# Four attentions with gated experts in turns on one core: a bias sum given another destination, and the third attention's queries made at the end of the quantised layer

## The edit

1. Attention 1: the sum of scores and bias goes to `pT`, into the buffer that the exponentials will fill, instead of back to PSUM. ScalarE takes the exponential from `pT` to `pT`. TensorE's wait of an attention 1 slot, two slots behind an exp slot, is for the sum (`biased`) and no longer for the exponential. The wait for the value matmuls that free a buffer moves from ScalarE to VectorE.
2. Attention 2: projection, copy and split of the queries leave the attention's own stage. They stand at the end of the group's quantised layer, one stage before: the projection on TensorE at due 52, into bank 5; the copy on ScalarE at due 53, into `ex[:, 0]`; the split on VectorE at due 54, with `ex[:, 1]` for the rest. The 12 stack DMAs stay where they were in SP's order, and wait also for the last scores of the attention before.

```diff
+        qf_ahead = ex[:, 0, :]
...
@@ tensor, attention
-                pe.wait_ge(*of("xT_ready", i, 7, n_T(LN_OF_ATT[a])))
-                pe.matmul(bank(3), W[L + "wq"][:], xT[s][:], start=True, stop=True).then_inc(sem("q_ps"), 1)
+                if a < 2:
+                    pe.wait_ge(*of("xT_ready", i, 7, n_T(LN_OF_ATT[a])))
+                    pe.matmul(bank(3), W[L + "wq"][:], xT[s][:], start=True, stop=True).then_inc(sem("q_ps"), 1)
...
-                    if k >= 2:
+                    if k >= 2 and a == 1 and slots[k - 2][0] == "exp":
+                        pe.wait_ge(sem("biased"), 2 * NK * i + slots[k - 2][1] + 1)
+                    elif k >= 2:
                         pe.wait_ge(*slot_read(m, slots[k - 2]))
@@ tensor, bit_layer, behind next_T(i, 1)
+                yield OVER[1] + 5.0
+                pe.wait_ge(*of("xT_ready", i, 7, n_T(LN_OF_ATT[2])))
+                pe.matmul(bank(5), W["l2_wq"][:], xT[i % 2][:], start=True, stop=True).then_inc(sem("q_ps"), 1)
@@ scalar, attention, exp slot
                         if a == 1:
                             act.wait_ge(sem("biased"), 2 * NK * i + v + 1)
+                            scores = pT[:, v % NPB, :]
                         else:
                             act.wait_ge(*upto("s2", m, v + 1))
-                        if v >= NPB:
-                            act.wait_ge(*upto("pv", m, v // 2 - 1))
-                        scores = ps[:, sl:sl + 2, :].rearrange("p n k -> p (n k)")
+                            if v >= NPB:
+                                act.wait_ge(*upto("pv", m, v // 2 - 1))
+                            scores = ps[:, sl:sl + 2, :].rearrange("p n k -> p (n k)")
@@ scalar, bit_layer, behind norm_T
+                yield OVER[1] + 6.0
+                act.wait_ge(*upto("q_ps", place(i, 2), 1))
+                act.activation(qf_ahead, bank(5), ACT.Copy, scale=SC).then_inc(sem("qf"), 1)
@@ vector
+            def query_parts(m, src, rest):
+                dve.wait_ge(*upto("qf", m, 1))
+                if m:
+                    dve.wait_ge(sem("q_stack"), 16 * HP * NSEG * m)
+                step(dve.tensor_copy(qp[:, 0, :], src))
+                step(dve.tensor_tensor(rest, src, qp[:, 0, :], ALU.subtract))
+                step(dve.tensor_copy(qp[:, 1, :], rest))
+                dve.tensor_tensor(qp[:, 2, :], rest, qp[:, 1, :], ALU.subtract).then_inc(sem("qp"), 1)
...
+                if a < 2:
+                    query_parts(m, qf[:], rest_a)
@@ vector, add_bias
-                    dve.tensor_tensor(both, both, full, ALU.add).then_inc(sem("biased"), 1)
+                    if v >= NPB:
+                        dve.wait_ge(*upto("pv", m, v // 2 - 1))
+                    to = pT[:, v % NPB, :].rearrange("p (g t k) -> p g t k", g=HP, t=2)
+                    dve.tensor_tensor(to, both, full, ALU.add).then_inc(sem("biased"), 1)
@@ vector, bit_layer, behind next_norm(i, 1)
+                yield OVER[1] + 7.0
+                query_parts(place(i, 2), qf_ahead, ex[:, 1, :])
@@ sync, attention, behind the wait for qp
+                if m:
+                    sp.wait_ge(*upto("s2", m - 1, 2 * NK))
```

More of the change, by code:

```diff
@@ L1009, in attention @@
                     yield 2.0
-                act.wait_ge(*upto("q_ps", m, 1))
-                if a == 1:
-                    ins = act.activation(qf[:], bank(3), ACT.Identity, bias=q_bias[:], scale=SC)
-                else:
-                    ins = act.activation(qf[:], bank(3), ACT.Copy if a else ACT.Relu, scale=SC)
-                ins.then_inc(sem("qf"), 1)
+                if a < 2:
+                    act.wait_ge(*upto("q_ps", m, 1))
+                    if a == 1:
+                        ins = act.activation(qf[:], bank(3), ACT.Identity, bias=q_bias[:], scale=SC)
+                    else:
+                        ins = act.activation(qf[:], bank(3), ACT.Relu, scale=SC)
+                    ins.then_inc(sem("qf"), 1)
                 if after is not None:
@@ L1271, in attention @@
                     yield 3.0
-                dve.wait_ge(*upto("qf", m, 1))
-                step(dve.tensor_copy(qp[:, 0, :], qf[:]))
-                step(dve.tensor_tensor(rest_a, qf[:], qp[:, 0, :], ALU.subtract))
-                step(dve.tensor_copy(qp[:, 1, :], rest_a))
-                dve.tensor_tensor(qp[:, 2, :], rest_a, qp[:, 1, :], ALU.subtract).then_inc(sem("qp"), 1)
+                if a < 2:
+                    query_parts(m, qf[:], rest_a)
                 yield 10.5 if a == 0 else 5.0
```

## The computation

```
x = x + tanh(g_xattn[n]) * attention_n(layernorm(x), context)
x = x + tanh(g_ffn[n])   * layer_n(layernorm(x))
```

```
scores = q . k / sqrt(8) + adj, masked      (attention 1)
scores = q . k / sqrt(8), masked            (attention 2; q = layernorm(x) @ wq)
out    = softmax(scores) . v
```

## Baseline

| | |
|---|---|
| median of 3 runs | 1885.97 us (1884.64 to 1895.82) |
| the profiled execution | 1888.9 us |
| its span in the trace | 1886.9 us |
| busy in the span: TensorE, VectorE, ScalarE, GpSimd | 72%, 52%, 40%, 21% |
| mean granted TensorE clock | 0.82 of full speed |

### Its profile

How to read it: one execution, slowest core, us unless ns; L and a number is a source line. 1 busy time by engine, 2 the same in 40 slices (tenths; PEclk the granted TensorE clock), 3 DMA queues, 4 the chain that set the end, 5 groups by cost and what they waited for, 6 DMA issues and landing times.

```text
span 1886.9 us, 21154 instructions
## 1 busy us (share of the span) xinstructions
PE 1367.3 (72%) x7836; PEld 668.9 (35%) x7836; DVE 989.7 (52%) x2268; ACT 756.1 (40%) x1106; POOL 398.3 (21%) x462
## 2 busy tenths in 40 slices
PE   3568979865758797867577797976575779785756
PEld 2324545441313344532212455544131334452111
DVE  2447546656664444452642764765666444345342
ACT  0035644421414153236367563443141415224635
POOL 4415021122111000015424502211211100001424
PEclk9668989877658798958669998998765989796959
DMA  8202132121010100013422312210101010002221
GB/s 260 62 18 62 46 70 55 35 51 17 16 19 19 17 1 1 1 23 95 67 63 51 68 47 62 52 46 17 18 18 17 19 17 2 1 0 43 70 64 59
DMA packets 49221, 78.57 MB, mean 42 GB/s; under 512 B 15056, under 2 KB 34272, under 8 KB 48496
## 3 DMA queue, kind: packets, MB, share of 16 engines
q0 software_dynamic: 18752, 34.69, 7.7%
q1 hardware_dynamic: 25616, 25.25, 6.7%
q10 hardware_dynamic: 4752, 17.30, 3.1%
HBM read 52.63 MB, written 2.10 MB: 29 GB/s over the span
## 4 chain that ended last, share of the span: by engine, by line
PE 50%; DVE 23%; issue 9%; ACT 8%; DMA 5%; POOL 3%; SPq 1%; ACTq 0%; POOLq 0%; DVEq 0%
PE ps L771 6%; DVE nm L1294 5%; PE ps L638 5%; PE ps L787 5%; PE ps L587 4%; PE ps L879 3%; PE ps L935 3%; PE ps L869 3%; PE ps L924 3%; PE ps L881 3%; PE ps L592 2%; ACT hT L1164 2%; DVE ps L1310 2%; PE ps L619 2%; DVE acc L1429 2%
## 5 line engine op out<-in xcount | busy, mean ns | idle before, releaser
L1294 DVE TENSOR_REDUCE nm<-ps 128x4 f32<-128x1024 f32 x192 | 230.9, 1221 | 127.8 <-PE ps L592 126.9
L1045 ACT ACTIVATE pT<-ps 128x1024 f32<-128x1024 f32 x192 | 194.1, 1027 | 149.2 <-DVE ps L1310 99.0
L1164 ACT ACTIVATE hT<-ps,w_l_b 128x512 f32<-128x512 f32 x256 | 158.9, 685 | 102.5 <-PE ps L924 100.1
L358 POOL TENSOR_TENSOR rstd<-vare,mhalf 128x4 f32<-128x4 f32 x40 | 41.0, 1025 | 719.6 <-DVE vare L1234 618.7
L771 PEld LDWEIGHTS ps<-l_ring,hT 128*128 128x128 f32 x1152 | 154.9, 206 | 89.5 <-issue 88.5
L771 PE MATMUL ps<-l_ring,hT 128*128 128x128 f32 x1152 | 160.4, 292 | 34.2 <-DVE acc L1429 31.3
L1499 DVE SCALAR_TENSOR_TENSOR hT<-ex,rl 128x512 f32<-128x512 f32 x144 | 108.5, 763 | 132.6 <-ACT rl L1097 112.5
L787 PE MATMUL ps<-xT,l_ring 128*128 128x512 f32 x288 | 163.0, 656 | 17.7 <-DMA l_ring<-in_l_wio 9.7
L924 PE MATMUL ps<-ex,w1s 96*128 96x512 bf16 x256 | 106.3, 457 | 62.4 <-ACT hT L1164 43.8
L405 POOL DMA_DIRECT2D kS<-kp x144 | 81.2, 572 | 324.5 <-PE ps L619 324.2
L1096 ACT ACTIVATE ex<-ps,l_exp_bias 128x512 f32<-128x512 f32 x144 | 99.1, 688 | 115.3 <-PE ps L787 114.4
(11 more groups left out here) (258 smaller groups left out, 2078.8 us busy)
## 6 DMA issues: line engine op xcount, KB each, us to landing
l_ring<-in_l_wio ACTq DMA_DIRECT2D x33, 512.0 KB, 3.7
gate<-f_gate_rows POOLq DMA_DIRECT2D x64, 256.0 KB, 3.8
kS<-kp POOLq DMA_DIRECT2D x144, 64.0 KB, 3.6
qS<-qp SPq DMA_DIRECT2D x144, 64.0 KB
w_l_w<-in_l_w SPq DMA_DIRECT2D x3, 1024.0 KB
ex<-gate POOLq DMA_DIRECT2D x24, 128.0 KB, 4.9
pT<-in_l_wo SPq DMA_DIRECT2D x1, 2048.0 KB
m<-in_mask_q POOLq DMA_DIRECT2D x4, 512.0 KB, 4.4
```

Of the source, the lines that this page charges most:

```text
L1045: act.activation(pT[:, v % NPB, :], scores, ACT.Exp).then_inc(sem("p_ready"), 1)
L1164: act.activation(hid3[:, n % 8, :], bank(5 + n % 2), ACT.Gelu, bias=W["l3_b1"][:, ep:ep + 1])\
L1294: dve.tensor_reduce(nm[:, 2 * b:2 * b + 2, :, j].rearrange("p t g -> p g t"), ps[:, sl:sl + 2, :].rearrange("p g (t k) -> p g t k", t=2), ...
```

## Timing with the edit

Run time went down by 0.95%.

The changed kernel took 1871.38 us (median of 6 runs, 1866.83 to 1877.52); the kernel before, run beside it, 1885.59 us. The ratio is 0.9905 with a 95% interval of 0.988 to 0.9931: 14.2 us less. The forecast was 1862, the range 1850 to 1877. The time lies in the range, just on the near side of the 1% mark (1867.1), with an interval that reaches to both sides of it; the prediction had given a gain of more than 1% the higher chance, 0.62 against 0.34. The profiled execution is the fastest of the six, 1866.83 us with a span of 1864.8, 22.1 us under the span before. A forecast of 23.8 us made on profiles looks confirmed by it; the medians say that it was too high. Both have to be explained. One execution of the kernel before, run beside four of the experiments, took 2520 us in a slow state and is left out.

A forecast was written before the change was run, and what follows sets the result against it. No engine is full; hand-overs between fixed-order queues bound the kernel. Removals at four attention 2 starts -29.7, inserted line +8.8, sums -2.9: -23.8 us, from 1885.97 to 1862.2 us; range 1850 to 1877.

The forecast's parts named there:

- The two starts beside the quantised layer: Attention 2 starts beside the quantised layer: idling before the first scores goes and the layer's chain comes earlier, 8.2 us each.
- the split's 1.57 us: Same starts: VectorE takes up the layer's row 1.57 us earlier because the query split no longer stands in front.
- The variant in which two stacks of twelve DMAs hold each other up: Key and query stacks share the DMA engines; if both took double, 2.8 us eaten at two starts.
- The two starts beside the gated experts: Attention 2 starts beside the gated experts: idling, projection and the split's hold on VectorE go, 6.7 and 6.6 us.
- 3.92 + 2.05 + 0.72: Stage (1,2)|(0,2): idling 3.92, projection 2.05, split holding VectorE's product 0.72 us; gain 6.7 us.
- 3.86 + 2.77: Same start in turn 3: 3.86 us of idling plus 2.77 us of other removals, gain 6.6 us.
- The inserted line: Projection, copy and split among the exponentials of the stage before cost 2 x 3.1 + 2 x 1.3 = +8.8 us.
- 496.65 + 8.75 = 505.4, where they now start at 502.26. Cost 3.1 us: Stage (1,1)|(0,1): projection, split, sums and heads' copy delay the next value matmuls by 3.1 us.
- The sums: Attention 1 sums to the probabilities' tile: half of TensorE's waits beside the first experts saved, -2.9 us; nothing beside the quantised layer.
- Half of what is released at the score is asked back at the values: Attention 1: value matmuls behind every second score still wait for the exponential, so half the released time is lost.
- The exponential from SBUF: ScalarE in attention 1: 0.02 us more per instruction by the rows, 1.4 us over 64, nothing on the path.
- Only the idling goes: Rival, chance 0.20: chain and experts keep their times, sums give nothing; 21.1 us gained, 8.8 lost, 1873.7 us.

The follow-up runs named there:

- late kernels: Changed kernel with the queries' projection, copy and split at dues 61.5, 62.3 and 63.3, some with other sum destination, wait or unread matmuls; 1847.01 to 1854.08 us.
- sum_only: Against the kernel before, only the sum to the tile of probabilities and its waits, queries as before; 1887.89 us, ratio 0.9992.
- three late kernels: Queries late: repeated as is, repeated with the sum in PSUM, and with sum in SBUF but TensorE waiting for the exponential; 1851.75, 1854.08, 1852.66 us.
- after: The changed kernel's first measurement and profile; 1871.38 us, ratio 0.9905 to the kernel before.
- after_again: The changed kernel measured a second time, nothing altered; 1875.86 us, ratio 0.9928 to the kernel before.
- queries_only: Changed kernel with the sum back in PSUM, so only the queries are moved ahead; 1868.04 us, ratio 0.9888 to the kernel before.
- late: Changed kernel with the queries' projection, copy and split moved to dues 61.5, 62.3 and 63.3; 1851.78 us, ratio 0.9803 to the kernel before.
- late_again: Repeat of the changed kernel with projection, copy and split at dues 61.5, 62.3 and 63.3; 1851.75 us, ratio 0.9829 to the kernel before.

## Review

### Why the prediction was right and where it was wrong

**The two starts beside the quantised layer** (8.2 us each): right. Both lose the idling and the split's 1.57 us; 8.5 us measured at the first scores, none of it given back by a late stack. The variant in which two stacks of twelve DMAs hold each other up did not occur: both are issued together (from 511.75 and 512.25 us on in stage (1,1)|(0,1)) and a DMA of the key stack lands after 4.2 us instead of 3.6 (medians of all 144), but 13.9 us into the next stage nobody waits for it.

**The two starts beside the gated experts** (6.7 and 6.6 us): the idling and the projection went, the size was off. At the first scores of (1,2)|(0,2) it was 26.07 us before (620.83 to 646.90 in the earlier trace rows) and 21.69 after, 4.4 us. Of the missing 2.3 us, 1.9 are the experts' second pair at the lower clock. In (3,2)|(2,2) it was 24.85 us before and 21.69 after, 3.2 us: there two pairs fell to the lower clock. The steps that failed are "3.92 + 2.05 + 0.72" and "3.86 + 2.77": they take the remaining instructions at their old durations, while these hang on the clock.

**The inserted line** (2 x 3.1 + 2 x 1.3 = +8.8 us): the mechanism was right to the instruction. In stage (1,1)|(0,1) the values started 8.55 us after the score ahead of the projection (494.94 to 503.49), where 8.75 had been written. In attention 2 the first scores came 8.5 us earlier and the last ones 7.6, so 0.9 us instead of 1.3. In attention 1 the late kernels confirm 3 us as the line's own price. What failed is the step "496.65 + 8.75 = 505.4, where they now start at 502.26. Cost 3.1 us", taken as the whole price: the steps counted durations in the queue and left out that behind an idle time of 3.5 us the matmuls run at half speed. That price, another 3 to 4 us per stage, was partly paid before the change as well, so against the kernel before the term was not far off. As a statement of what can be had it was far off: the late kernels' stages of 101.9 to 105.1 us are shorter than the same stages before (109.1 and 105.4), which no step of mine could give. How much of that belongs to the change is open, since without any inserted line sum_only took 108.7 and 102.6.

**The sums** (-2.9 us): by the waits 0. "Half of what is released at the score is asked back at the values" should have read "all": 13.6 us of waits before, 14.0 after. The time of sum_only (0.9992, 0.9967 to 1.0017) agrees with that, but could not tell it from -2.9. That the sums change nothing beside the quantised layer agrees with the three late kernels, within 2.4 us of each other.

**The exponential from SBUF**: forecast 0.02 us more by the rows, measured 1.057 against 1.027, 0.03 us. In 64 instructions that is 1.9 us, and the time of sum_only shows none of it. The estimate of 0.043 us from the fixed cycles in the Trainium skill ("VectorE: DVE Perf Modes", the section on the errata of SBUF sources) was 0.013 us too high.

**The total.** The lengths of the touched stages in the profiles, both turns, in us:

| kernel | attention 1, (1,1)\|(0,1) and (3,1)\|(2,1) | attention 2 beside the layer | attention 2 beside the gated experts | all six |
|---|---|---|---|---|
| before | 109.1 + 105.4 | 89.4 + 87.9 | 119.5 + 119.6 | 630.9 |
| sum_only | 108.7 + 102.6 | 89.1 + 87.1 | 119.2 + 118.8 | 625.5 |
| after | 111.8 + 111.0 | 80.4 + 80.2 | 113.3 + 114.8 | 611.5 |
| after_again | 108.2 + 111.0 | 80.1 + 80.2 | 114.7 + 114.8 | 609.0 |
| queries_only | 108.3 + 111.1 | 80.2 + 80.0 | 114.7 + 114.7 | 609.0 |
| late | 104.9 + 102.7 | 79.2 + 80.2 | 113.4 + 112.9 | 593.3 |
| late_again | 102.5 + 102.5 | 79.3 + 80.1 | 113.4 + 112.8 | 590.6 |

Against the profile before, the six stages lost 19.4 and 21.9 us; against that of sum_only, which takes the same time as the kernel before, 14.0 and 16.5. So the terms are known only with the spread between profiled executions (each pair is after, after_again):

| term | forecast | against before | against sum_only |
|---|---|---|---|
| starts beside the gated experts | -13.3 | -11.0, -9.6 | -9.9, -8.5 |
| starts beside the layer, with their inserted line | -13.8 | -16.7, -17.0 | -15.6, -15.9 |
| inserted line in attention 1 | +6.2 | +8.3, +4.7 | +11.5, +7.9 |

The profiles of before and after differ by 22.1 us, the medians by 14.2. Of the 7.9 us between, 3.3 lie in the profiled execution of before, which is above the median of its six, and 4.6 in that of the changed kernel, which is below its own. That 14.0 us against sum_only come close to the medians is no proof that its profile is the better base: its span (1887.4 us) is as long as that of before, and what its six stages lack, stages that the change does not touch have more. So it was luck of the profiled executions that 22.1 us seemed to confirm 23.8, and that the time fell within the range is owed in part to errors of opposite sign: the starts beside the layer gave more than forecast, those beside the gated experts less. "Only the idling goes", the first rival, lies at 1873.7 and closer to the median than the forecast, but not for its reason: the 1.57 us of the layer's chain was gained, and what fell short is the gated starts, the sums, and, by most of these profiles, the clock behind the inserted line.

### What to carry to other kernels

When a step is moved to where an engine has slack, place it ahead of a wait that the receiving queue has anyhow, not ahead of the instruction that ends one: three due times were worth more than the whole transfer of the work, 1852 against 1871 us. Look in the rows ahead of and behind every grown wait of TensorE whether the matmuls take twice as long; that cost is not in a sum of durations. And where one profile stands for before, compare also with a variant that takes the same time: here that moved six stages by 5 us at the same total. Set each profiled execution against the median of its own kernel before its span is used to confirm a forecast.

### What the runs showed of the hardware

TensorE's clock moves the stages of this kernel by as much as the edits do. One stage with the same 410 to 415 matmuls took 111.8, 108.2, 104.9 or 102.1 us, at a granted clock of 0.67, 0.71, 0.71 and 0.78; two executions of the same changed kernel already differ by 3.6 us in it. Matmuls that nobody reads, put into an idle time of 3.5 us ahead of the values, kept what follows at full clock up to the next wait and shortened the tail by some 3 us; put where 0.9 us is idle they saved nothing; put ahead of the gated experts' stage they changed nothing. What decides the third case, and why the tail after a short wait comes up to full clock by itself in the late kernels, no run here says. The fastest kernels are the late ones, 1847 to 1854 us.
